# Inverse root of the attention RMS by a power on GpSimd, lambda inside the projections, and the ternary weights' loads and stores on the queue of the transposing DMAs

**Trace summary.** One profiled execution on the slowest core, in us unless ns is written; L12 is line 12 of the kernel. 1 busy time (PEld: TensorE's weight loads), 2 busy tenths in 40 slices (PEclk: granted clock), 3 DMA queues, 4 the chain that ended last, 5 costly groups with the idle time before them and its releaser, 6 DMA issues. The chain is left out here.

```text
span 3130.8 us, 44547 instructions; the slowest of 8 cores (3105.1 to 3130.8 us)
## 1 busy us (share of the span) xinstructions
PE 2621.2 (84%) x12992; PEld 1236.8 (40%) x12992; DVE 2059.2 (66%) x2945; ACT 1638.3 (52%) x3244; POOL 541.4 (17%) x673
## 2 busy tenths in 40 slices
PE   4876999999956666666666679979999999999998
PEld 2432444444423333333333334434443444444443
DVE  3774777777668887888887855515799646825820
ACT  3542444444379999999999931123333252053121
POOL 0000000000023332333332310000003301410423
PEclk9998999999967787787877789989999999999999
DMA  5512987877367778788788679942213522622444
GB/s 142 155 50 88 271 219 208 215 205 207 114 126 152 148 148 171 148 147 174 148 156 164 129 180 281 263 132 61 88 56 101 167 61 95 198 68 91 135 153 149
DMA packets 482399, 466.83 MB, mean 149 GB/s; under 512 B 342897, under 2 KB 384370, under 8 KB 464754
## 3 DMA queue, kind: packets, MB, share of 16 engines
q1 hardware_dynamic: 441762, 352.82, 43.7%
q0 software_dynamic: 40400, 111.16, 15.6%
HBM read 342.26 MB, written 73.40 MB: 133 GB/s over the span
## 5 line engine op out<-in xcount | busy, mean ns | idle before, releaser
L811 ACT ACTIVATE eb<-psE 128x1024 bf16<-128x1024 f32 (+7 forms) x768 | 608.7, 876 | 2.3 <-PE psE L779 1.9
L592 PE MATMUL psP<-attT,pw 128*128 128x512 bf16 x2560 | 555.4, 380 | 13.6 <-PEq L245 10.9
L1262 PE MATMUL psD<-dnw,K 128*128 128x512 fp8e4 x2048 | 453.6, 384 | 14.4 <-ACT gb L1323 8.7
L592 PEld LDWEIGHTS psP<-attT,pw 128*128 128x128 bf16 x2560 | 250.7, 98 | 317.3 <-issue 17.5
L1231 PE MATMUL psU<-fxq,upw 128*128 128x512 bf16 x1536 | 349.6, 381 | 17.7 <-DMA upw<-w_h 17.7
L822 ACT ACTIVATE P<-eb,R 128x128 bf16<-128x128 bf16 (+15 forms) x256 | 332.7, 1300 | 38.3 <-DMA PT<-P 34.2
L775 PE MATMUL psE<-kg,qh 128*128 128x512 bf16 (+3 forms) x640 | 221.6, 447 | 154.7 <-ACT eb L811 140.7
L775 PE MATMUL psE<-pw,qh 128*128 128x512 bf16 (+3 forms) x640 | 216.7, 437 | 151.5 <-ACT eb L811 150.3
L1262 PEld LDWEIGHTS psD<-dnw,K 128*128 128x128 bf16 x2048 | 202.4, 99 | 266.2 <-issue 33.1
L1411 POOL TENSOR_TENSOR gb<-gb,fsx 128x512 f32<-128x512 f32 x64 | 93.5, 1460 | 972.7 <-ACT gb L1323 951.8
L1323 ACT ACTIVATE gb<-psD,beta 128x512 f32<-128x512 f32 x64 | 44.0, 688 | 414.1 <-PE psD L1262 344.7
(11 more groups left out here) (170 smaller groups left out, 4215.9 us busy)
## 6 DMA issues: line engine op xcount, KB each, us to landing
w<-wffn SPq DMA_DIRECT2D x64, 1024.0 KB, 7.1
aw<-wffn POOLq DMA_DIRECT2D x64, 512.0 KB, 6.0
ow<-wffn SPq DMA_DIRECT2D x32, 1024.0 KB, 11.7
upw<-w_h SPq DMA_DIRECT2D x128, 256.0 KB, 2.6
dnw<-w_h SPq DMA_DIRECT2D x64, 512.0 KB, 4.6
pw<-wkq POOLq DMA_DIRECT2D x20, 1024.0 KB, 14.4
xt<-x POOLq DMA_DIRECT2D x16, 1024.0 KB, 5.6
qT_h<-qkst POOLq DMA_DIRECT2D x32, 512.0 KB, 5.1
```

What stands on the lines that cost most here:

```text
L592: op = e.matmul(psP[n % NP][:, :], wst[u % 3][:, ec, (i // 4) * 128:(i // 4 + 1) * 128], xn[:, ec, (i % 4) * 512:(i % 4 + 1) * 512], start ...
L811: e.activation(eb[c][t % (4 - c)][:, b * 128:(b + nb) * 128], psE[u % 3][:, 0:nb * 128], AF.Exp, scale=ISQ, accum_out=Za[:, a:a + 1]).then ...
L1262: op = e.matmul(psD[i][:, :], K2[:, 8 * k8 + k, i * 128:(i + 1) * 128], dnw[n % 3][:, k, :], start=(k8 == 0 and k == 0), stop=(k8 == 3 and ...
```

**Old kernel.**

| what | before |
|---|---|
| measured, median of 3 | 3128.96 us (3126.19 to 3265.96) |
| the profiled execution's own time | 3132.32 us |
| its span, slowest core (all: 3105.1 to 3130.8) | 3130.8 us |
| TensorE busy, whole span | 2621.2 us (84%) |
| VectorE busy | 2059.2 us (66%) |
| ScalarE busy | 1638.3 us (52%) |
| GpSimd busy | 541.4 us (17%) |
| DMA, q1 (hardware) and q0 (software) | 43.7% and 15.6% of 16 engines |

**Computes.**

```python
xn = layernorm(x)                                   # x: (8, 2048, 2048) f32
q = rope((xn @ Wq).reshape(b, s, 16, 2 * 128)); k = rope((xn @ Wk).reshape(b, s, 4, 2 * 128))
v = (xn @ Wv).reshape(b, s, 4, 128)                 # k and v repeated for 4 heads each
energy = einsum('bqhad,bkhad->bahqk', q, k)         # two score maps a per head, causal mask
scores = softmax(energy / sqrt(128))
lam = exp(sum(lq1 * lk1, -1)) - exp(sum(lq2 * lk2, -1)) + LAM_INIT     # one per head
diff = softmax(mask(scores[:, 0] - lam * scores[:, 1]))
att = einsum('bhqv,bvhd->bqhd', diff, v)
att = att * rsqrt(mean(att * att, -1) + 1e-8) * rms_w * (1 - LAM_INIT)
s = att.reshape(b, s, 2048) @ Wo
# ternary weights: scale = mean(abs(w)), wq = clip(round(w / scale), -1, 1) * scale
h = hbitlinear(xn, w_up)       # Hadamard transform, 8-bit activations, ternary weights 2048 -> 4096
f = hbitlinear(relu(h) ** 2, w_down)                                 # 4096 -> 2048
out = x + s * silu(f)
```

**Modification.** The block for lambda goes. Its constants are loaded by SyncE at the head of the front, with a wait of TensorE, ScalarE and VectorE for them; the four lambda inputs are loaded, and lambda computed, between units 56 and 74 of the 160 units of the projections. In the attention the logarithm and the exponential on ScalarE that made the inverse root become one power with exponent -0.5 on GpSimd, and VectorE scales the mean square by one more small operation. The loads and stores of the ternary weights move from GpSimd's queue to SyncE's, where they stand between the transposes.

```diff
-def _lambda(nc, sem, dve, g):
...
 def _front(nc, sem, dve, g):
...
             @blk.gpsimd
             def _(e):
-                for t in range(3, 16):
-                    e.wait_ge(xnd, t - 2)
+                for t in range(16):
+                    if t >= 3:
+                        e.wait_ge(xnd, t - 2)
                     e.dma_start(out=xt[t % 3][:, :],
                                 in_=x[t * 128:(t + 1) * 128, :]).then_inc(ld[t % 3], 16)
...
             @blk.sync
             def _(e):
+                for n in ("eps1", "idn", "h128b", "nh128b", "idf", "ones", "h128f", "tri",
+                          "rmsr", "onr", "onc", "half4"):
...
+                    e.dma_start(out=to[:, :], in_=g[src][:, :]).then_inc(g["cload"], 16)
...
                 moments(0)
+                e.wait_ge(g["cload"], 16 * 12)
...
 def _project(nc, sem, dve, g):
...
+                    if n == 60:
+                        e.wait_ge(lmul, 2)
+                        for k in range(2):
+                            e.matmul(psM[0:1, 16 + 16 * k:32 + 16 * k], g["onc"][:, :], laml[k][:, :],
+                                     start=True, stop=True).then_inc(lmm, 1)
...
 def _attention(nc, sem, dve, attT, g):
...
             @blk.sync
...
+                def load(j):
+                    if j >= 3:
+                        e.wait_ge(tq, j - 2)
+                    e.dma_start(out=w32[j % 3][:, :], in_=wffn[j // 2, :, (j % 2) * 1024:
+                                                               (j % 2 + 1) * 1024]
+                                ).then_inc(tl[j % 3], 16)
+
+                def save(j):
+                    e.wait_ge(tq, j + 1)
+                    e.dma_start(out=w8_h[j // 2, :, (j % 2) * 1024:(j % 2 + 1) * 1024],
+                                in_=w8t[j % 2][:, :]).then_inc(ts[j % 2], 16)
...
                     if t % 4 == 2 and t >= 14:
                         lay((t - 14) // 4)
+                    if t in slots:
+                        save(slots[t])
+                        if slots[t] + 3 < 64:
+                            load(slots[t] + 3)
...
             @blk.scalar
...
-                def logarithm(m):
-                    e.wait_ge(msd, m + 1)
-                    if m >= 2:
-                        e.wait_ge(rsd, m - 1)
-                    e.activation(lnb[m % 2][:, :], ms[m % 2][:, :], AF.Ln,
-                                 scale=1.0 / (128.0 * CR * CR)).then_inc(lnd, 1)
-
-                def inverse_root(m):
-                    if m >= 2:
-                        e.wait_ge(nd, m - 1)
-                    e.wait_ge(lnd, m + 1)
-                    e.activation(rsb[m % 2][:, :], lnb[m % 2][:, :], AF.Exp,
-                                 scale=-0.5).then_inc(rsd, 1)
...
             @blk.vector
...
-                    e.tensor_add(ms[m % 2][:, :], ms[m % 2][:, :], zz[m % 2][:, :]).then_inc(msd, 1)
+                    dve(e, e.tensor_add(ms[m % 2][:, :], ms[m % 2][:, :], zz[m % 2][:, :]))
+                    e.tensor_scalar(ms[m % 2][:, :], ms[m % 2][:, :], 1.0 / (128.0 * CR * CR), None,
+                                    AO.mult).then_inc(msd, 1)
...
             @blk.gpsimd
...
-                for j in range(3):
-                    load(j)
+                def inverse_root(m):
+                    e.wait_ge(msd, m + 1)
+                    if m >= 2:
+                        e.wait_ge(nd, m - 1)
+                    e.tensor_tensor(rsb[m % 2][:, :], ms[m % 2][:, :], g["half4"][:, :],
+                                    AO.pow).then_inc(rsd, 1)
+
...
-                    if s - 1 in slots:
-                        save(slots[s - 1])
-                        if slots[s - 1] + 3 < 64:
-                            load(slots[s - 1] + 3)
...
+                    if part == 3 and 0 <= m < NM:
+                        inverse_root(m)
```

More of the change, by code:

```diff
@@ L100, in build_program @@
     eps1d = dt("eps1d", [128, 1], F32, "ExternalInput")
+    half4d = dt("half4d", [128, 4], F32, "ExternalInput")
     onesd = dt("onesd", [128, 128], F32, "ExternalInput")
@@ L117, in build_program @@
         thr = sbuf("thr", [128, 4], F32)
+        half4 = sbuf("half4", [128, 4], F32)
         wsu_s = sbuf("wsu_s", [1, 1], F32)
@@ L142, in build_program @@
             xload = [sem(f"n_ld{i}") for i in range(3)]
+            cload, lload = sem("c_ld"), sem("l_ld")
             wload = [sem(f"p_wl{i}") for i in range(3)]
@@ L145, in build_program @@
                 xt = [alloc(px, f"xt{i}", [128, 2048], F32) for i in range(3)]
-                _lambda(nc, sem, dve, locals())
                 _front(nc, sem, dve, locals())
@@ L150, in build_program @@
             qh01 = [alloc(pk, f"qh{i}", [128, 2 * T], BF16) for i in range(2)]
+            laml = [alloc(pk, f"lam_l{i}", [128, 16], F32) for i in range(4)]
             _project(nc, sem, dve, locals())
@@ L263, in _ @@
             def _(e):
+                for n in ("eps1", "idn", "h128b", "nh128b", "idf", "ones", "h128f", "tri",
+                          "rmsr", "onr", "onc", "half4"):
+                    to = g[n + "_s"] if n + "_s" in g else g[n]
+                    src = {"rmsr": "rmswd", "onr": "ones_rd", "onc": "ones_cd"}.get(n, n + "d")
+                    e.dma_start(out=to[:, :], in_=g[src][:, :]).then_inc(g["cload"], 16)
                 def store_v(t):
@@ L519, in _project @@
     tl = [sem(f"p_tl{i}") for i in range(3)]
+    lmul, lmm, lex, lsub = (sem("l_" + n) for n in ("mul", "mm", "ex", "sub"))
     reda, red, col, wmm, rt, wrep = (sem("w_" + n) for n in ("reda", "red", "col", "mm", "rt", "rep"))
@@ L535, in _project @@
         rtmp = [sb("rtmpu", [1, 1]), sb("rtmpd", [1, 1])]
+        row1, row2, lamrow = sb("row1", [1, 16]), sb("row2", [1, 16]), sb("lamrow", [1, 16])
+        laml = g["laml"]
         psP = [ph.enter_context(nc.psum_tensor(f"psP{i}", [128, 512], F32)) for i in range(NP)]
@@ L544, in _ @@
             def _(e):
+                for l, d in zip(g["laml"], g["lqk"]):
+                    e.dma_start(out=l[:, :], in_=d[:, :]).then_inc(g["lload"], 16)
                 for c in range(2):
@@ L596, in _ @@
                     op.then_inc(mm, 1)
+                    if n == 60:
[3 more added lines that the diff above has]
+                                     start=True, stop=True).then_inc(lmm, 1)
+                    if n == 70:
+                        e.wait_ge(lsub, 1)
+                        e.matmul(psM[:, 48:64], g["onr"][:, :], lamrow[:, :],
+                                 start=True, stop=True).then_inc(lmm, 1)
                     if n == 148:
+                        e.wait_ge(wrep, 1)
                         e.wait_ge(col, 2)
@@ L623, in _ @@
                     e.copy(out=Xs[b][64:128, :], in_=ps[0:64, :]).then_inc(sw, 1)
+                    if n == 64:
+                        e.wait_ge(lmm, 2)
+                        e.activation(row1[:, :], psM[0:1, 16:32], AF.Exp)
+                        e.activation(row2[:, :], psM[0:1, 32:48], AF.Exp).then_inc(lex, 1)
+                    if n == 74:
+                        e.wait_ge(lmm, 3)
+                        e.copy(out=g["neglam"][:, :], in_=psM[:, 48:64]).then_inc(wrep, 1)
                     if n == 156:
@@ L654, in _ @@
                         nj += 1
+                    if n == 56:
+                        e.wait_ge(g["lload"], 64)
+                        for k in range(2):
+                            e.tensor_mul(laml[k][:, :], laml[k][:, :],
+                                         laml[k + 2][:, :]).then_inc(lmul, 1)
+                    if n == 67:
+                        e.wait_ge(lex, 1)
+                        dve(e, e.tensor_sub(lamrow[:, :], row1[:, :], row2[:, :]))
+                        e.tensor_scalar(lamrow[:, :], lamrow[:, :], float(LAM), -1.0, AO.add,
+                                        AO.mult).then_inc(lsub, 1)
                     if n == 145:
@@ L735, in lay @@
                         "p q c -> p (q c)"), transpose=True).then_inc(laid[m % 2], 16)
+                def load(j):
[8 more added lines that the diff above has]
+                                in_=w8t[j % 2][:, :]).then_inc(ts[j % 2], 16)
                 keys_values(1)
+                for j in range(3):
+                    load(j)
                 for t in range(NT):
@@ L755, in _ @@
                     e.wait_ge(laid[i], 16 * 32)
+                for i in range(2):
+                    e.wait_ge(ts[i], 16 * 32)
             @blk.tensor
@@ L844, in _ @@
                         second_exp(s - SK)
[L845 to L849, removed]
             @blk.vector
@@ L886, in raw @@
                         e.wait_ge(nd, m - 1)
-                        e.wait_ge(lnd, m - 1)
+                        e.wait_ge(rsd, m - 1)
                     e.tensor_copy(araw[m % 2][:, :, :], psA[m % 2][:, :, :]).then_inc(ar, 1)
@@ L968, in _ @@
                         squares(m)
-                for i in range(2):
-                    e.wait_ge(ts[i], 16 * 32)
```

(3 more changed lines are left out.)

**Predicted.** The prediction took ScalarE to set the pace in attention, busy 308.74 of 320 us. Minus 27 (ScalarE), minus 8 (start) and plus 12 (queue) made about minus 23 us: 3106 us, range 3075 to 3150.

**After the run.** Slower: a run takes 0.77% more time than it did.

The changed kernel takes 3152.42 us against 3128.96 us, a ratio of 1.0077 with a 95% interval of 1.0066 to 1.0089: slower by about 24 us. Its profiled execution has a span of 3150.9 us on the slowest core (3131.3 to 3150.9 over the cores).

What follows compares the result with a forecast made beforehand.

Steps and rivals of the forecast that it cites:

- the strongest to the other side: At every change of head in attention, delayed transposes stall ScalarE 4 to 5 us, adding 75 us: about 3170 us; no own chance.
- the loads and stores on the transposing queue: SyncE's queue in attention: ScalarE's waits for landed transposes grow 0.5 to 1 us a head, 8 to 16 us over 16 heads.
- The row of 18.77 us: SyncE's four issues of the widest tiles in attention, read as 18.77 us spent issuing, so its queue is nearly full there.
- The gain on ScalarE: Attention: removing 64 pairs of small activations, and most of a wait, saves some 25 to 30 us.
- the two thirds allowed for: ScalarE in attention: about two thirds of the 31.4 us busy time of 53 activation pairs counted as saved, because neighbours overlap.
- The wait of 10.2 us for the mean square: ScalarE's wait in the profiled attention window; most of its 10.2 us was counted as saved.
- Lie on engines with room and cost nothing: Attention: the power, VectorE's extra operation and GpSimd's freed issuing cost nothing that ScalarE would notice.
- The start: Kernel start: without the lambda block, layer-norm statistics start as loads land, gaining 9 us, less 1 us disturbance in the projections.

**Why the prediction was wrong.**

The forecast was 23 us faster (3106 us, at most 3150 us); the kernel became 24 us slower. It did so by the way that had been named as the strongest to the other side: each load delays the transpose behind it, and ScalarE stalls 4 to 5 us at every change of head. The stalls came at about 4 us; the 75 us that they were to add did not, for a reason given below.

**The main cause, and the term that failed: the loads and stores on the transposing queue.** The prediction saw that ScalarE's waits for landed transposes must grow, but put 0.5 to 1 us a head on it, 8 to 16 us in all. It is 22.6 us: with loads and stores back on GpSimd's queue and nothing else undone the kernel took 3129.78 us instead of 3152.42 us. Its place is known too: on the core of the profile ScalarE waits 61.3 us, about 4 us at each of the 15 changes of head, ahead of the fourth tile, which reuses the buffer of the widest tile, and the pair of DMAs was issued directly ahead of that tile's transpose. From the end of that tile's exponential to the landing of its transpose it takes 11.1 us in the changed kernel, 8.4 us in the kernel before and 8.0 us with the queue moved back (medians): 2.7 to 3.1 us a head, not 0.5 to 1. With that one pair in four issued seven tiles later, still on SyncE's queue, the fourth tile's wait was 9.2 us and the kernel took 3126.78 us.

The Trainium skill, DMA: Bandwidth & Descriptors, section on queues, rings and completion order, says that an SDMA engine takes descriptors of one ring in order but goes round between the rings of different queues packet by packet. By that rule a load on GpSimd's queue shares the engines with a transpose, while one on SyncE's goes first. The traces agree in direction: from issue to landing the widest tile's transpose takes 7.0 us in the changed kernel and 6.7 us with the loads alone on SyncE's queue, but 4.7 us with loads and stores on GpSimd's and 4.0 us with the stores alone on SyncE's (medians).

**The wait is larger than its price.** ScalarE's wait for transposes is 69 us in the changed kernel and 19 us with the queue moved back (medians of the cores), 50 us less for 22.6 us of time. In return its wait for the map that VectorE combines is 3 us in the one and 27 us in the other, as if VectorE had caught up while ScalarE stood waiting for transposes. One wait hides the other, so neither can be added to the time in full; here less than half of the first came back as time.

**The row of 18.77 us was misread.** The prediction took it as time that SyncE spends on four issues and so found the queue nearly full. The row runs from the first issue to the end of the last and holds waits for ScalarE; the issues in it take about half. What the kernel before does show is that issuing the fifteenth and sixteenth tile's transposes takes 3.6 and 2.9 us (medians) against 1.2 us for a narrow tile, so the queue did hold up its issuer at the widest tiles. It also shows that nothing was left to absorb a delay: the fourth tile's exponential started 0.08 us after the landing that it waits for.

What stays open is the price of a single transfer. The loads alone on the queue cost about 14 us (5 to 23 us by the interval), the stores alone about 8 us (3 to 13 us), and the stores do not delay the widest tile's transpose.

**The gain on ScalarE: less work went, and less of it was time.** The prediction took 25 to 30 us off the time for 64 pairs of small activations. ScalarE's busy time in attention went from about 897 us to 885 to 887 us, so some 10 to 12 us: neighbouring short instructions overlap more than the two thirds allowed for. The wait of 10.2 us for the mean square that was mostly booked as a gain lies outside the attention. It is two waits, shown here on the core that the prediction read:

```profile
1820.90 0.20 ACT L830 ACTIVATE lnb<-ms 128x4 f32<-128x4 f32 x1 [2.76 <-DVE ms L896]
...
1828.81 0.20 ACT L830 ACTIVATE lnb<-ms 128x4 f32<-128x4 f32 x1 [7.42 <-DVE ms L896]
```

Both come after the last second exponential, which starts at 1815.65 us, when ScalarE has nothing else to do, and all eight cores show them (9.8 to 10.8 us). Taking the activations away did not give that time back: on core 3 the output projection's first matmul starts 18.2 us after the last second exponential in the kernel before, and 18.6 us after it with the power and the scaling in place of the activations. And ScalarE's work is not the time: it was busy for 897 of 931 us, and when work went, waits grew. Even in the best case, with the power on GpSimd, no added VectorE operation and loads and stores on GpSimd's queue, attention took 928.1 us against 931.8 us with the two activations left on ScalarE: about a third of the 11 us.

**"Lie on engines with room and cost nothing": wrong for VectorE.** This is the second step that failed, and it is why even without the queue move nothing was gained. With loads and stores back on GpSimd's queue VectorE is busy for some 767 of 936 us of the attention (core 4), but its operations depend on each other, and it waits for other engines for only about 30 us: the other gaps are its own. In that kernel, with the power on GpSimd and the one added 128x4 scaling on VectorE, ScalarE waited 26.4 us for the map that VectorE combines, 20.3 us of it at the widest tile, and attention took 937.3 us against 931.2 us before. The scaling, in the same trace, with the operations around it on VectorE:

```profile
1512.39 0.16 DVE L865 TENSOR_TENSOR ms<-ms,zz 128x4 f32<-128x4 f32 x1
1512.66 0.17 DVE L866 TENSOR_SCALAR ms<-ms 128x4 f32<-128x4 f32 x1
1512.77 0.17 DVE L831 RECIPROCAL R<-Za 128x2 f32<-128x2 f32 x1
```

The add starts at 1512.39 us and the scaling at 1512.66 us, 0.27 us later, because it must wait for the add; the next, independent operation starts only 0.11 us after the scaling. So the scaling lengthens VectorE's row by about 0.27 us, 17 us over 64 of them. Without it, its factor put once into the RMS weights, that wait fell to 10.1 us, and the kernel stood at 0.9970 of before instead of 1.0006. The power itself, 1.04 us each on GpSimd (median), did no measurable harm there.

The Trainium skill, VectorE: DVE Perf Modes, section on the drain that can't be avoided, says that the next operation on VectorE does not start until the pipe is empty and that one which is not held starts earlier, and its rules for kernel authors ask for fewer operations. The trace agrees: the scaling, which waits for the add, starts 0.27 us after an operation shown as 0.16 us, while the independent reciprocal starts 0.06 us before the scaling has ended.

**The start: mechanism right, size 2 to 7 us instead of 8.** 8 us net were predicted; attention begins 6.8 us earlier in the profiled execution of the changed kernel, and 2 to 6 us earlier in those of the other kernels with the same start. The first statistics start when the first load lands, as foreseen, but the second now wait until 18.77 us for the last constant. The kernel with lambda moved alone stands at 0.9984 (0.9955 to 1.0013) of before, about 5 us, which its interval doesn't tell from nothing.

**The sum in numbers that were measured:** minus 7 us at the start of the attention; minus 10 us of ScalarE's work in attention and plus 16 us of its idle time (50 instead of 34 us with loads and stores back on GpSimd), which makes attention 6 us longer; plus 23 us of the queue, which is the measured difference of the two kernels. That is plus 22 us; 24 were measured.

**What to carry to other kernels.**

Before putting a transfer on a queue, find the transfer on it that some engine waits for next and keep everything else from standing directly ahead of it. Here moving one pair in four took the whole cost away. An engine at 80% busy whose gaps are its own dependencies, as VectorE here, can be full; there a small dependent operation is to be priced from start to start, and a constant factor belongs where it is applied once. A wait in a profile is not its price: when one engine's wait goes, another's may come to light. And before a row of several instructions is read as work, look whether it holds waits.

**What the runs showed of the hardware that had not been expected.**

A power over 128x4 values on GpSimd, with its exponent in a second tensor, takes little more than a microsecond. Group of that operation in the kernel with loads and stores back on GpSimd's queue (times in ns, minimum, median, maximum):

```profile
L912 POOL TENSOR_TENSOR rsb<-ms,half x64: 1017/1037/1574, 917.3 to 1824.1; 128x4 f32<-128x4 f32 x64
```

On ScalarE the two activations that it replaces were shown with 303 and 290 ns, but took only 10 to 12 us of ScalarE's time for 64 pairs, about 0.17 us a pair.

A store of 128 KB on the transposing queue may cost more of the time, for its size, than a load of 512 KB: about 8 us for 64 of them against 14 us for 64 loads. The intervals, 3 to 13 and 5 to 23 us, do not settle it. What is clear is that the loads delay the landing of the transpose behind them by 2 to 3 us (6.7 and 7.0 us from issue to landing, against 3.9 to 4.9 us where no load stands there), and the stores do not.
